# Probabilities of 59 attention steps turned by VectorE block transposes and a trip through DRAM, in place of TensorE transposes

## The diff under test

Steps 2 to 60 no longer use TensorE to turn `probs`. VectorE transposes 32 x 32 blocks into `p_blocks`; one 512 KB transfer writes them to DRAM and another reads them back with the blocks in their places (`p_back`). ScalarE then copies the high part, GpSimd (VectorE before) subtracts the low part. In these steps the values product stands at the end of the next step, behind the output projection. Steps 0, 1, 61, 62 and 63 still turn on TensorE. The banks that the transposes leave free take the projected queries and turned keys of later pairs. The sums of the second query tile (`q_norm`, tile 1) move from the odd step to the even step, behind its maxima. The weights of the next group are loaded in pieces between the transfers.

```diff
+TURNED_FIRST = 2
+TURNED_LAST = G * NB - 3
+        p_blocks = put("p_blocks", [P, 4, 2 * P])
+        p_back = put("p_back", [P, 4, 2 * P])
...
+        def by_dma(n):
+            return TURNED_FIRST <= n < TURNED_LAST
+        def banks_of(pair):
+            return (proj_a, proj_b) if pair < 2 else (bank[2], bank[3])
+        def back_rows(c):
+            return p_back[:, :, c * P:c * P + P].rearrange("p i (h b) -> p h i b", h=R)
+        def pt_cols(t, c):
+            return t[:, c, :].rearrange("p (h i b) -> p h i b", i=4, h=R)
...
 # SyncE
+            def move_blocks(n):
+                times = dma_before(n)
+                sp.wait_ge(blocks_ready, 2 * times + 2)
+                sp.dma_start(p_dram[times % 2].rearrange("(p x) -> p x", p=P), p_blocks[:, :, :].rearrange("p j x -> p (j x)"))\
+                  .then_inc(blocks_sent[0], 16)
+                sp.wait_ge(blocks_sent[0], 16 * (times + 1))
+                if times:
+                    sp.wait_ge(back_lo_ready, 2 * times)
+                sp.dma_start(p_back[:, :, :], p_dram[times % 2].rearrange("(i m x) -> m i x", i=4, x=2 * P))\
+                  .then_inc(blocks_back[0], 16)
...
+            for n in range(G * NB):
+                if by_dma(n):
+                    move_blocks(n)
+                next_weights(n // NB, n % NB)
...
 # GpSimd
+            def back_low(n):
+                for c in range(2):
+                    pool.wait_ge(pt_hi_ready, 2 * n + (c + 1))
+                    pool.tensor_tensor(pt_cols(pt_lo, c), back_rows(c), pt_cols(pt_hi, c).bitcast(F32), ALU.subtract)\
+                        .then_inc(back_lo_ready, 1)
             def one_group(g):
-                for b in range(0, NB, 2):
-                    next_pair = g * PAIRS + (b // 2 + 1)
+                for b in range(NB):
+                    n, next_pair = g * NB + b, g * PAIRS + (b // 2 + 1)
                     if b == 2:
                         wo_low(g)
+                    if b == 5 and before_end(g, b, 3):
+                        wkv_low(g + 1)
                     if b == 6 and before_end(g, b, 2):
                         wq_low(g + 1)
-                    if before_end(g, b, 2) and not (isinstance(g, int) and g == 0 and b == 0):
+                    if n >= 1 and by_dma(n - 1):
+                        back_low(n - 1)
+                    if b % 2 == 0 and before_end(g, b, 2) and n > 0:
                         k_root(next_pair)
-                    if b == 4 and before_end(g, b, 4):
-                        pool.wait_ge(bias_ready, g * NB + 6)
-                        wkv_low(g + 1)
-                    if before_end(g, b, 2):
-                        q_root(next_pair, (b // 2 + 1) % 2)
+                    if b % 2 == 1 and before_end(g, b, 1):
+                        q_root(next_pair, next_pair % 2)
...
 # ScalarE
+            def back_high(n):
+                act.wait_ge(o_done, n)
+                for c in range(2):
+                    act.wait_ge(blocks_back[0], 16 * (dma_before(n) + 1))
+                    act.activation(pt_cols(pt_hi, c), back_rows(c), ACT.Copy).then_inc(pt_hi_ready, 1)
...
+                    if n >= TURNED_FIRST + 2:
+                        o_high(n - 2, n % 2)
+                    if b % 2 == 1 and n > 1 and before_end(g, b, 1):
+                        for half in range(2):
+                            v_high(next_pair, half, par)
...
                     exps(n, b)
+                    if b % 2 == 1 and n > 1 and before_end(g, b, 1):
+                        q_copy(next_pair, range(0, 1))
+                    if prev and by_dma(n - 1):
+                        back_high(n - 1)
                     if b % 2 == 0 and before_end(g, b, 2):
                         for half in range(2):
-                            kv_high(next_pair, half, par)
+                            if n == 0:
+                                kv_high(next_pair, half, par)
+                            else:
+                                k_copy(next_pair, half)
...
 # VectorE
+            def turn_blocks(n):
+                dve.wait_ge(probs_ready, 4 * n + 4)
+                for c in range(2):
+                    if dma_before(n):
+                        dve.wait_ge(blocks_sent[0], 16 * dma_before(n))
+                    dve.transpose(p_blocks[:, :, c * P:c * P + P].rearrange("p j (h b) -> p j h b", h=R),
+                                  probs[:, :, c * P:c * P + P].rearrange("p h (a j) -> p j h a", j=4))\
+                       .then_inc(blocks_ready, 1)
...
                     maxima(n)
-                    if after_start(g, b, 1):
+                    if n == 2:
                         pt_low(n - 1)
+                    if b % 2 == 0:
+                        if n > 2:
+                            q_norm(g * PAIRS + b // 2, range(1, 2))
+                        dve.wait_ge(q_rstd_ready, g * PAIRS + (b // 2 + 1))
+                    bias_of(n, b)
                     if b % 2 == 1 and before_end(g, b, 1):
                         k_low(next_pair, par)
-                    if b % 2 == 0:
-                        dve.wait_ge(q_rstd_ready, g * PAIRS + (b // 2 + 1))
-                    bias_of(n, b)
+                    if n >= 3:
+                        add_y(n - 3, (b - 3) % NB)
+                    if n >= TURNED_FIRST + 2:
+                        o_low(n - 2, n % 2)
...
                     normalise(n)
+                    if by_dma(n):
+                        turn_blocks(n)
                     if b % 2 == 1 and before_end(g, b, 1):
-                        q_norm(next_pair)
+                        q_norm(next_pair, range(0, 1))
...
 # TensorE
+                if by_dma(n):
+                    pe.wait_ge(back_lo_ready, 2 * dma_before(n) + 2)
+                else:
+                    pe.wait_ge(pt_lo_ready, 2 * pe_before(n) + 2)
...
-                    if after_start(g, b, 1):
+                    if 1 <= n <= TURNED_FIRST:
                         turn_probs(n - 1)
                     scores(g, b, 0)
                     scores(g, b, 1)
...
-                    if after_start(g, b, 1):
+                    if n == TURNED_FIRST:
                         weigh_values(g, b - 1)
                     if ahead:
                         (kv_half, q_half)[b % 2](ng, np_, 1)
-                    back = (g, b - 2) if b >= 2 else (g - 1, b + NB - 2)
-                    if after_start(g, b, 2):
-                        project_out(*back, range(0, 2))
+                    if n >= 2:
+                        project_out((n - 2) // NB, (n - 2) % NB, range(0, 2))
                     if b % 2 == 1 and ahead:
                         turn_q(g * PAIRS + (b // 2 + 1))
-                    if after_start(g, b, 2):
-                        project_out(*back, range(2, R))
+                    if n >= 2:
+                        project_out((n - 2) // NB, (n - 2) % NB, range(2, R))
+                    if n > TURNED_FIRST:
+                        weigh_values((n - 1) // NB, (n - 1) % NB)
```

More of the change, by code:

```diff
@@ L59 @@
 EARLY = 6
+TURNED_FIRST = 2
+TURNED_LAST = G * NB - 3
 LAST = 2
 def build(nc, x, ctx, ctx_t, g_xattn, g_ffn, wq, wkv, wo, q_w, k_w, w_gate, w_up, w_down, router_w, router_b,
-          router_bias, s_w, s_b12, r_w, e_b, rows_dram, y_dram, out):
+          router_bias, s_w, s_b12, r_w, e_b, rows_dram, y_dram, p_dram, out):
     with ExitStack() as top:
@@ L322, in build @@
         p_turned, pt_hi_ready, pt_lo_ready = sem("p_turned"), sem("pt_hi_ready"), sem("pt_lo_ready")
+        blocks_ready, back_lo_ready = sem("blocks_ready"), sem("back_lo_ready")
+        blocks_sent = [sem(f"blocks_sent{i}") for i in range(2)]
+        blocks_back = [sem(f"blocks_back{i}") for i in range(2)]
         o_done, o_hi_ready, o_lo_ready = sem("o_done"), sem("o_hi_ready"), sem("o_lo_ready")
@@ L327, in build @@
         wd_loaded = [sem(f"wd_loaded{i}") for i in range(2)]
-        ctx3_rows_loaded = [sem(f"ctx3_rows_loaded{i}") for i in range(2)]
-        ctx3_cols_loaded = [sem(f"ctx3_cols_loaded{i}") for i in range(2)]
+        ctx3_rows_loaded = blocks_sent
+        ctx3_cols_loaded = blocks_back
         s_loaded = sem("s_loaded")
@@ L346, in build @@
         y_stored = [sem(f"y_stored{i}") for i in range(2)]
-        y_loaded = tiles_loaded + [sem(f"y_loaded{i}") for i in range(PAIRS, NB)]
+        y_loaded = tiles_loaded + ctx_loaded
         r_added = sem("r_added")
@@ L409, in loaded_at, with ctx3_loaded_at @@
         def loaded_at(t):
-            return 32 if t < PAIRS else 16
+            return 32
+        def ctx3_loaded_at(t):
+            before = TURNED_LAST - TURNED_FIRST if t % 2 == 0 else 0
+            return 16 * before + 16 * (t // 2 + 1)
         def three(eng, out_ap, a_hi, a_lo, b_hi, b_lo, start, stop):
@@ L444, in after_first, with dma_before, pe_before, probs_taken @@
             return not (isinstance(e, int) and e == 0)
+        def by_dma(n):
+            return TURNED_FIRST <= n < TURNED_LAST
+        def dma_before(n):
```

(163 more changed lines are left out.)

52 lines of the change are left out of this document (13 added, 39 removed).

## What the kernel has to compute

```python
kv = jnp.concatenate([context, latents], axis=1)              # 256 keys a batch
q = rms_norm(latents @ Wq, q_norm_w)                          # 32 heads of 128
k = rms_norm(kv @ Wk, k_norm_w); v = kv @ Wv                  # 8 heads of 128
scores = jnp.einsum('bhgqd,bhkd->bhgqk', qg, k) * scale
probs = jax.nn.softmax(scores, axis=-1)
out = jnp.einsum('bhgqk,bhkd->bhgqd', probs, v)
x = x + jnp.tanh(g_xattn[0]) * (out @ Wo)
```

## Baseline

| what | before |
|---|---|
| median of 3 runs | 1187.12 us |
| profiled execution, span | 1187.1 us, 19757 instructions |
| TensorE matmuls busy | 1174.1 us, 99% |
| TensorE weight loads busy | 1009.8 us, 85% |
| VectorE busy | 805.0 us, 68% |
| ScalarE busy | 582.8 us, 49% |
| GpSimd busy | 323.5 us, 27% |
| granted TensorE clock | 9 (tenths, 9 is 90% or more) in all 40 slices |
| chain that ended last | PE 92%, DVE 5%, issue 1%, ACT 1% |

### One profiled run, no edit

The page is one execution under the profiler, slowest core; times in us unless marked ns, Lnnn a source line. Parts: engine busy times, 40 slices in busy tenths (PEclk is TensorE's granted clock), DMA queues, the critical chain, the costliest instruction groups (busy, mean ns, idle before and its releaser), DMA issues.

```text
span 1187.1 us, 19757 instructions
## 1 busy us (share of the span) xinstructions
PE 1174.1 (99%) x6979; PEld 1009.8 (85%) x6979; DVE 805.0 (68%) x2402; ACT 582.8 (49%) x1352; POOL 323.5 (27%) x297
## 2 busy tenths in 40 slices
PE   8999999999999999999999999999999999999998
PEld 7888889888888888888988888988788877778776
DVE  6867676666666666666666767668877768875355
ACT  5645555544545545554554555555444445533432
POOL 4513032121303312121231213112333312235542
PEclk9999999999999999999999999999999999999999
DMA  7001000110101011010100100002122212673316
GB/s 284 14 23 54 1 36 19 37 36 1 54 1 37 19 36 36 1 54 1 37 26 29 37 1 1 2 1 56 32 81 81 83 54 73 233 298 107 103 41 248
DMA packets 36309, 70.22 MB, mean 59 GB/s; under 512 B 5858, under 2 KB 22242, under 8 KB 34166
## 3 DMA queue, kind: packets, MB, share of 16 engines
q1 hardware_dynamic: 30726, 56.65, 14.1%
q0 software_dynamic: 3760, 8.40, 2.2%
q10 hardware_dynamic: 1728, 3.93, 0.8%
HBM read 60.57 MB, written 12.32 MB: 61 GB/s over the span
## 4 chain that ended last, share of the span: by engine, by line
PE 92%; DVE 5%; issue 1%; ACT 1%; DMA 0%; another core or an unknown queue 0%; POOL 0%; DVEq 0%
PE bank L414 24%; PE bank L416 24%; PE bank L415 23%; PE bank L2273 5%; PE bank L1949 4%; PE bank L2122 3%; PE bank L1891 2%; PE bank L2285 2%; PE bank L1859 1%; PE bank L1929 1%; PE bank L2133 1%; PE bank L2261 1%; PE bank L2142 1%; DVE x_sb L1792 0%; DMA x_sb<-x 0%
## 5 line engine op out<-in xcount | busy, mean ns | idle before, releaser
L879 ACT ACTIVATE probs<-bank,exp_bias,q_rstd 128x256 f32<-128x256 f32 x256 | 141.3, 563 | 109.0 <-DVE exp_bias L1255 109.0
L1266 DVE TENSOR_TENSOR o_lo<-bank,o_hi 128x512 fp32r<-128x512 f32 x64 | 44.2, 691 | 172.8 <-ACT o_hi L872 172.8
L414 PE MATMUL bank<-wkv_hi,kv_src_lo 128*128 128x256 f32 x512 | 144.9, 283 | 0.0
L416 PE MATMUL bank<-wkv_hi,kv_src_hi 128*128 128x256 f32 x512 | 144.9, 283 | 0.0
L415 PE MATMUL bank<-wkv_lo,kv_src_hi 128*128 128x256 f32 x512 | 144.8, 283 | 0.0
L645 POOL TENSOR_TENSOR q_rstd<-q_var,minus_half 128x8 f32<-128x8 f32 x32 | 52.4, 1638 | 311.9 <-DVE q_var L1234 311.9
L868 ACT ACTIVATE pt_hi<-bank 128x512 fp32r<-128x512 f32 x128 | 69.6, 596 | 116.2 <-PE bank L1949 114.5
L414 PE MATMUL bank<-wo_hi,o_lo 128*128 128x512 f32 x256 | 104.2, 407 | 1.4 <-DVE o_lo L1266 1.2
L414 PE MATMUL bank<-wq_hi,kv_src_lo 128*128 128x512 f32 x256 | 103.2, 403 | 1.4 <-DVE k_lo L1216 1.4
L1247 DVE TENSOR_REDUCE row_max<-bank 128x2 f32<-128x512 f32 x128 | 85.0, 685 | 24.3 <-PE bank L416 23.5
L416 PE MATMUL bank<-wo_hi,o_hi 128*128 128x512 f32 x256 | 101.5, 396 | 0.0
(11 more groups left out here) (300 smaller groups left out, 3063.2 us busy)
## 6 DMA issues: line engine op xcount, KB each, us to landing
weights<-r_w SPq DMA_DIRECT2D x16, 768.0 KB, 9.3
wq_raw<-wq SPq DMA_DIRECT2D x8, 1024.0 KB, 5.1
wo_raw<-wo SPq DMA_DIRECT2D x8, 1024.0 KB, 4.9
wkv_raw<-wkv SPq DMA_DIRECT2D x8, 512.0 KB, 3.5
gu_raw<-w_gate SPq DMA_DIRECT2D x10, 256.0 KB, 3.4
gu_raw<-w_up SPq DMA_DIRECT2D x10, 256.0 KB, 3.8
wd_raw<-w_down SPq DMA_DIRECT2D x10, 256.0 KB, 3.8
y_back<-y_dram SPq DMA_DIRECT2D x5, 512.0 KB, 9.1
```

Source lines behind the costliest of these rows:

```text
L414: eng.matmul(out_ap, a_lo, b_hi, start=start, stop=False)
L416: return eng.matmul(out_ap, a_hi, b_hi, start=False, stop=stop)
L879: act.activation(probs[:, h, :], scores_ps[h // 2][:, (h % 2) * 256:(h % 2) * 256 + 256], ACT.Exp, bias=exp_bias[:, h:h + 1], scale=q_rstd ...
L1266: dve.tensor_tensor(o_lo[:, par, :], o_ps[:, :], o_hi[:, par, :].bitcast(F32), ALU.subtract)\
```

## Forecast, written ahead of the run

The prediction took TensorE, busy 99% of the span, as the bound: 1187.1 - 46.6 of turns + 11 + 37 of waits for low parts = 1188.5, said as 1190.0 us, range 1163.0 to 1216.0.

## On the chip

Slower: a run takes 8.5% more time than it did.

The kernel after takes 1287.52 us (1287.05 to 1288.52), beside 1187.3 us of the kernel before in the same comparison: a ratio of 1.0846, 95% interval 1.0831 to 1.0861. It is 100 us slower, and outside the predicted range.

A forecast was written before the change was run, and what follows sets the result against it.

The forecast's parts named there:

- The saving: TensorE, 59 of 64 steps: eight transposes fewer save 0.79 us each, 46.6 us in all, leaving about 1140.5 us without new waits.
- The trip fits: Probabilities through DRAM and back: two 512 KB transfers near 3.5 us each land well inside the following step.
- The wait for the low parts: TensorE's values product, even steps: 0.75 us in about 15 steps, 11 us; in steps 2 and 6, 2.7 us in 14, 37 us.
- one date to meet, the values product: Work replacing the transposes leaves TensorE but must meet a date: the values product, now ending the next step.
- The late root: GpSimd, even steps: q_rstd starts about 1.9 us after the scores' end, behind the maxima, and takes 1.64: 3.5 us.

## Looking back

### Why the prediction was wrong

**Main cause.** The change put the sums of the second query tile, and so GpSimd's reciprocal root of them, behind the row maxima of the even step. That delays a chain which runs, mostly on VectorE, all the way round the step: the bias of the exponentials, the exponentials (on ScalarE), the normalise, the block transposes, the keys' norm, the scaled keys, which TensorE turns right behind the next scores. With the sums put back alone the kernel took 1182.99 us in place of 1287.52; with that move alone, the kernel before went from 1187.48 to 1245.49 us. The second cause is GpSimd's low part of the probabilities, which falls on VectorE's normalise and holds it to 3.2 us where it takes 1.14 alone (in steps 2 and 6 of a group to 4.1, of which the low parts of the weights make about 1); with the low part held until the normalise is done, and nothing else, the kernel took 1238.16 us. With that low part left out but for one column of each half it still took 1221.26 us, so the collision is not the whole cause. The block transposes, which stand ahead of the keys' norm, are the third part: with the keys' norm ahead of them, and nothing else, the kernel took 1233.07 us. With the sums put back and the low part held it took 1141.41, with the block transposes where they were. These two edits together gave back 146.1 us, nearly the sum of 104.5 and 49.4.

**The saving: right.** 59 turns of 0.79 us on TensorE were to save 46.6 us and leave 1140.5 without new waits. With the sums put back and the low part held, where TensorE waited 0.7 us in all for keys and not at all for the new low parts, the kernel took 1141.41.

**The trip fits: right.** Two transfers near 3.5 us, through DRAM and back, were to land well inside the next step. The medians are 2.6 and 3.9 us, and with the low part started still later the kernel was faster.

**The wait for the low parts: right in steps 0 and 4 of a group, too long in steps 2 and 6.** The root was forecast to be ready 3.5 us after the scores' end, the low parts 9.4 us after it, and the values product to wait 0.75 us; the trace shows 3.5, 9.3 and a wait of 0.80. In steps 2 and 6, where low parts of the weights stand ahead, it was to wait 2.7 us. The low parts did end as forecast (11.1 us after the scores' end in step b = 2, where 11.3 was said), but TensorE itself came to the values product at 9.5 us and not at 8.6, in part because it had already waited 0.33 us for the output's low parts. So the waits were 1.6 us in step 2 and 1.95 in step 6. In all 36.9 us, where 48 were forecast.

**The step that failed: that the replaced work had one date to meet, the values product.** The late root was seen and followed as far as the low parts, and no further. The same root delays the normalise and with it all that VectorE does behind it, and a second date hangs there, the keys that TensorE turns behind the next scores. Nothing in the sum stood for it. It cost 68.2 us of waits in 30 pairs of steps, more than the date that was forecast. Three lengths met on that chain: 2.9 us of sums and root, 2.1 us more of normalise, 2.1 us of block transposes. Other work left the same stretch of VectorE, so the keys were scaled not 7 but 3.3 us later: 15.3 us after the start of the maxima, against 12.0 in the kernel before. To find it before, one had to follow VectorE's queue to the end of the step and ask of each result who waits for it and when. The trace of the kernel before had the answer, the keys scaled and then turned:

```profile
498.37 0.87 DVE L1211 TENSOR_SCALAR k_rows<-k_rows,k_rstd 128x128 f32<-128x128 f32 x4 [1.12 <-POOL k_rstd L641]
...
500.00 0.60 PE L1929 MATMUL bank<-ident,k_rows 128*128 128x128 f32 x4
```

They are ready at 498.37 + 0.87 = 499.24 us and turned at 500.00, with 0.8 us to spare.

**Not foreseen: the collision.** The forecast gave GpSimd's operations a time of their own and VectorE none for them. The normalise is four calls of `tensor_scalar` from SBUF to SBUF, 0.35 us each when GpSimd is idle; under GpSimd's two subtracts two of the four took 1.39 and 1.36 us, and the last ended 0.16 us behind the second subtract. The Trainium skill, in "SBUF — State Buffer", section "Who interferes with whom", says that GpSimd shares one pair of ports with VectorE as an exclusive lock, and names `tensor_scalar` among the operations that may need it; the one that comes second waits for the other's end. The trace agrees in these times. In steps 2 and 6 the low parts of the weights, which now follow the late root, meet VectorE too. In step b = 2:

```profile
514.18 5.04 POOL L703 TENSOR_TENSOR wo_lo<-wo_raw,wo_hi 128x512 fp32r<-128x512 f32 x4
...
514.25 1.24 DVE L1359 SCALAR_TENSOR_TENSOR exp_bias<-row_max,q_rstd 128x4 f32<-128x4 f32 x1 [1.75 <-POOL q_rstd L712]
...
518.07 4.12 DVE L1388 TENSOR_SCALAR probs<-probs,row_inv 128x256 f32<-128x256 f32 x4
```

The bias, 0.16 us in the ordinary step, took 1.24, and the exponentials came 1.1 us later still.

**Not foreseen: the clock.** TensorE's mean granted clock was 0.981 over the span. In the odd step behind b = 2, after TensorE's wait of 2.5 us for the keys, it was 0.50 from 527.23 to 529.00 us, the lower of its two levels (1.2 GHz), back at 1.00 from 531, and 0.88 over the step. Over the span (1 - 0.981) x 1285.9 = 24.4 us of full clock were lost. With the sums put back and the low part held it was 1.0.

**The account.** -46.6 us of turns, +68.2 for the keys, +36.9 for the low parts and at most +24.4 of clock make +82.9 of the span's +98.8 us. Some 16 us stay open: smaller waits (6.0 for the output's low parts) and starts after waits, which were not told apart.

### What to carry to other kernels

When work leaves the busiest engine, list every date that the engines now loaded have to meet in a step, not only that of the moved result: a queue in order delays all that stands behind the late operation. A small move of a few short sums can cost more than the trip through DRAM beside it, if it starts a chain with little to spare: here 58 us by itself in the kernel before. Place GpSimd's large operations where VectorE reads PSUM or transposes, as in the rows below, not where it works from SBUF to SBUF.

### What the runs showed of the hardware

VectorE's block transposes did not mind GpSimd. In the odd step b = 1 of the kernel after, VectorE and GpSimd in the timeline:

```profile
503.46 2.11 DVE L1374 STREAM_TRANSPOSE p_blocks<-probs 128x512 f32<-128x512 f32 x2
503.97 2.54 POOL L745 TENSOR_TENSOR pt_lo<-p_back,pt_hi 128x512 fp32r<-128x512 f32 x2 [6.86 <-ACT pt_hi L960]
505.49 1.16 DVE L1333 CUSTOM_DVE_ANT_0 k_junk<-q_rows 128x128 f32<-128x128 f32 x1
...
506.59 0.28 DVE L1333 CUSTOM_DVE_ANT_0 k_junk<-q_rows 128x128 f32<-128x128 f32 x1
```

The two transposes took 2.11 us under the low part, and 2.08 without it; the first sum of squares, with its two inputs in SBUF, took 1.16 us until GpSimd was done, the next 0.28. Subtracts that read PSUM did not mind either: the output's low part took 0.67 us under the weights' low parts in step b = 2, and 0.68 in step b = 0 with GpSimd idle. One transpose of 128 x 512 float32 took 1.085 us on average, read at every fourth element: 0.47 elements a nanosecond in each partition. By the Trainium skill, "Vector Engine (DVE) Microarchitecture Reference", section "The reshape front-end and per-opcode configuration", the transpose sustains one element per cycle in each lane; at the 0.96 GHz that the Trainium skill, "Trainium Kernel Development and Optimization", section "NeuronCore Architecture", gives for VectorE, this is an estimate of 0.53 us. The measured time is twice that, and decides; whether the step of four elements in the read is the reason, no run here shows.
